# One transfer per expert for the bf16 weights, and one running sum in the fourth layer

### What is the reference?

```python
# second layer
sorted_inputs = jnp.take(x2d, token_idx, axis=0).astype(jnp.bfloat16)
layer_w0 = jax.lax.ragged_dot(sorted_inputs, gate_k, group_sizes, preferred_element_type=jnp.bfloat16)
layer_w1 = jax.lax.ragged_dot(sorted_inputs, up_k, group_sizes, preferred_element_type=jnp.bfloat16)
intermediate = jax.nn.silu(layer_w0) * layer_w1
expert_out = jax.lax.ragged_dot(intermediate, down_k, group_sizes, preferred_element_type=jnp.bfloat16)
out = jnp.einsum('tke,tk->te', unsorted, routing_weights.astype(jnp.float32))
...
# fourth layer
xg = jnp.zeros((E, C, D), x.dtype).at[e_s, pos_c].add(jnp.where(valid[:, None], x[tok_s], 0.0))
h = jax.nn.silu(jnp.einsum('ecd,efd->ecf', xg, w1)) * jnp.einsum('ecd,efd->ecf', xg, v1)
y = jnp.einsum('ecf,efd->ecd', h, w2)
yr = y[e_s, pos_c] * jnp.where(valid, w_s, 0.0)[:, None]
return jnp.zeros((T, D), x.dtype).at[tok_s].add(yr)
...
x = x + _L3_ffn_ref(...)
```

### Which lines change?

The bf16 gate, up and down weights of an expert lie side by side in one DRAM tensor, 128 rows of 2560 values; the 32 rows that the down weights lack are filled with zeros in the first stage. One DMA loads them, into one of 8 homes instead of 4, and the separate load of the down weights is gone in the second layer. A plan row's fields are put in another order, and SP and TensorE read only those that they use: SP three once for a tile of the second layer (before, four twice), TensorE two (before, four). In all layers SP asks for a tile's rows one tile ahead of its weights. In the fourth layer every addition goes onto the output rows themselves and waits for the one just before it; the second sum, its fill and `total_stage` are gone.

```diff
-EXPERT, HOME, OLD_HOME, FRESH = range(4)
+EXPERT, FRESH, HOME, OLD_HOME = range(4)
...
-    def read(self, eng, n):
-        row = self.plan[0:1, bass.ds(n, 1), :].rearrange("a n f -> a (n f)")
+    def __init__(self, nc, plan, r):
+        self.nc, self.plan, self.total, self.count = nc, plan, r.total, r.homes
+
+    def read(self, eng, n, first, last):
+        row = self.plan[0:1, bass.ds(n, 1), first:last + 1].rearrange("a n f -> a (n f)")
...
-        fields = self.read(eng, n)
-        return self.within(fields[EXPERT], self.total - 1), self.within(fields[HOME], RING - 1), self.within(fields[FRESH], 1)
+        expert, fresh, home = self.read(eng, n, EXPERT, HOME)
+        return self.within(expert, self.total - 1), self.within(home, self.count - 1), self.within(fresh, 1)
...
-        fields = self.read(eng, n)
-        return self.within(fields[HOME], RING - 1), self.within(fields[OLD_HOME], RING - 1)
+        home, old_home = self.read(eng, n, HOME, OLD_HOME)
+        return self.within(home, self.count - 1), self.within(old_home, self.count - 1)
...
-            sp.dma_start(sums[0][TOKENS:, :], blank[:, 0:DIM]).then_inc(filled, 16)
-            sp.dma_start(sums[1].rearrange("(a p) n -> p a n", p=r_out.tile),
-                         blank[:, 0:DIM].unsqueeze(1).broadcast_to([r_out.tile, TOKENS // r_out.tile + 1, DIM])).then_inc(filled, 16)
+            sp.dma_start(out_rows[TOKENS:, :], blank[:, 0:DIM]).then_inc(filled, 16)
...
-                    pool.wait_ge(filled, 48)
+                    pool.wait_ge(filled, 32)
...
-        wgu, wd = s.sb("wgu", [P, RING, CT, 2 * inner], dtype), s.sb("wd", [IP, RING, IC, DIM], dtype)
+        if d_dram is None:
+            both, split = s.sb("both", [P, r.homes, CT * 2 * inner + IC * DIM], dtype), CT * 2 * inner
+            wgu = both[:, :, 0:split].rearrange("p h (k n) -> p h k n", k=CT)
+            wd = both[0:IP, :, split:].rearrange("p h (k n) -> p h k n", k=IC)
+        else:
+            wgu, wd = s.sb("wgu", [P, RING, CT, 2 * inner], dtype), s.sb("wd", [IP, RING, IC, DIM], dtype)
...
+            def rows(t):
+
+                if sums is not None:
+                    after(sp, facts_kept, 2 * (t.n - RING + 1))
+                s.apart(sp, x_turned, t.n - RING + 1)
+                sp.dma_start(xg[t.j][:, :], x_rows[bass.ds(t.n * T, T), :]).then_inc(xg_in[t.j], 16)
+
+            rows(Tile(0, 0))
+
             def step(t, turn, k):
+                ahead = t.back(-1)
+                if ahead.exists(n_t):
+                    rows(ahead)
                 if t.exists(n_t):
-                    if planned:
+                    if d_dram is None:
+                        e, at, fresh = planned.load_of(sp, t.n)
+                        after(sp, gu_done, t.n - RING + 1)
+                        sp.dma_start(both[:, bass.ds(at, 1), :].rearrange("p a n -> p (a n)"),
+                                     gu_dram[bass.ds(e, 1), :, :].rearrange("e p n -> (e p) n"), cond=fresh).then_inc(gu_in[t.j], 16)
+                    elif planned:
                         e, at, fresh = planned.load_of(sp, t.n)
                         after(sp, gu_done, t.n - RING + 1)
                         sp.dma_start(whole(wgu, at), gu_dram[bass.ds(e, 1), :, :].rearrange("e p n -> (e p) n"), cond=fresh)\
                     else:
                         after(sp, gu_done, t.n - RING + 1)
                         sp.dma_start(whole(wgu, t.j), gu_dram[bass.ds(t.n, 1), :, :].rearrange("e p n -> (e p) n")).then_inc(gu_in[t.j], 16)
-                    if sums is not None:
-                        after(sp, facts_kept, 2 * (t.n - RING + 1))
-                    sp.dma_start(xg[t.j][:, :], x_rows[bass.ds(t.n * T, T), :]).then_inc(xg_in[t.j], 16)
...
                 d = t.back(2)
-                if d.exists(n_t):
+                if d_dram is not None and d.exists(n_t):
...
-                after(pool, summed[t.j % 2], 16 * (2 * t.q - 2 + t.j // 2 + 1))
+                after(pool, summed, 16 * (t.n - RING + 1))
                 after(pool, y_kept, t.n - RING + 1)
                 s.apart(pool, xg_in[t.j], 16 * (t.q + 1))
                 pool.tensor_copy(ids[t.j][:, :], xg[t.j][:, DIM:DIM + 1].bitcast(INT32)).then_inc(facts_kept, 1)
...
-                after(pool, summed[d.j % 2], 16 * (2 * d.q + d.j // 2))
+                after(pool, summed, 16 * d.n)
                 s.apart(pool, y_kept, d.n + 1)
-                pool.indirect_dma_start(sums[d.j % 2], bass.IndirectOffsetOnAxis(ap=ids[d.j][:, :], axis=0), y[d.j][:, :], None,
-                                        compute_op=ALU.add).then_inc(summed[d.j % 2], 16)
+                pool.indirect_dma_start(sums, bass.IndirectOffsetOnAxis(ap=ids[d.j][:, :], axis=0), y[d.j][:, :], None,
+                                        compute_op=ALU.add).then_inc(summed, 16)
...
-                pe.wait_ge(down_in[t.j], 16 * (t.q + 1))
+                if d_dram is not None:
+                    pe.wait_ge(down_in[t.j], 16 * (t.q + 1))
...
-                    after(dve, summed[t.j % 2], 16 * (2 * t.q - 2 + t.j // 2 + 1))
+                    after(dve, summed, 16 * (t.n - RING + 1))
...
-def total_stage(nc, name, sums, out_rows):
-
-    N, WIDE = 4, 4 * DIM
-    with Stage(nc, name) as s:
-        parts = [[s.sb(f"part{k}{j}", [P, WIDE]) for j in range(2)] for k in range(N)]
-        parts_in, added, stored = [s.sem(f"parts_in{k}") for k in range(N)], s.sem("added"), s.sem("stored")
-        rows = lambda t: t[0:TOKENS, :].rearrange("(p a) n -> p (a n)", p=P)
-        block = s.block()
-
-        def load(eng, j):
-            for k in range(N):
-                eng.dma_start(parts[k][j][:, :], rows(sums[j])[:, k * WIDE:(k + 1) * WIDE]).then_inc(parts_in[k], 16)
-
-        @block.scalar
-        def _(act):
-            load(act, 1)
-
-        @block.sync
-        def _(sp):
-            load(sp, 0)
-            for k in range(N):
-                sp.wait_ge(added, k + 1)
-                sp.dma_start(rows(out_rows)[:, k * WIDE:(k + 1) * WIDE], parts[k][0][:, :]).then_inc(stored, 16)
-            sp.wait_ge(stored, 16 * N)
-
-        @block.vector
-        def _(dve):
-            for k in range(N):
-                dve.wait_ge(parts_in[k], 32)
-                dve.tensor_tensor(parts[k][0][:, :], parts[k][0][:, :], parts[k][1][:, :], ALU.add).then_inc(added, 1)
...
-    r0, r1, r3 = Route(16, 17, 4, P), Route(64, 64, 8, P, seq_major=True), Route(64, 64, 8, 64, capacity=64, seq_major=True)
+    r0, r1, r3 = Route(16, 17, 4, P), Route(64, 64, 8, P, seq_major=True, homes=8), Route(64, 64, 8, 64, capacity=64, seq_major=True)
...
-    l1_gu, l1_dn = scratch("l1_gate_up_bf", l1_gate_up.shape, BF16), scratch("l1_down_bf", l1_down.shape, BF16)
+    experts, down_rows, split = l1_gate_up.shape[0], l1_down.shape[1], l1_gate_up.shape[2]
+    l1_w = scratch("l1_weights_bf", [experts, P, split + l1_down.shape[2]], BF16)
+    l1_gu, l1_dn, l1_pad = l1_w[:, :, 0:split], l1_w[:, 0:down_rows, split:], l1_w[:, down_rows:, split:]
...
+            pad, pad_ready, padded = s.sb("pad", [P - down_rows, l1_down.shape[2]], BF16), s.sem("pad_ready"), s.sem("padded")
...
                 sp.dma_start(xT[:, :], x).then_inc(x_in, 16)
+                sp.wait_ge(pad_ready, 1)
+                sp.dma_start(l1_pad.rearrange("e p n -> p e n"), pad[:, :].unsqueeze(1).broadcast_to([P - down_rows, experts, l1_down.shape[2]]))\
+                  .then_inc(padded, 16)
                 sp.wait_ge(constants_in, 48)
+                sp.wait_ge(padded, 16)
 
             @block.vector
             def _(dve):
+                dve.memset(pad[:, :], 0.0).then_inc(pad_ready, 1)
...
-                y_rows = sparse(s, 1, r1, BF16, 192, l1_router, l1_gu, l1_dn, slot_of, weight_of,
+                y_rows = sparse(s, 1, r1, BF16, 192, l1_router, l1_w, None, slot_of, weight_of,
                                 beside_send=lambda t: weights(t, ident_bf))
             chain_stage(nc, "chain", r1, r3, weights, xT, hT, ident, ident_bf, ones, before_seq, slot_of, weight_of, y_rows,
-                        ratios[1], ratios[2], l3_router, x_rows, sums)
-
-        tiles_stage(nc, "tiles3", r3, FP32, 192, ident, x_rows, None, l3_gate_up, l3_down, sums=sums)
-        total_stage(nc, "total", sums, out_rows)
+                        ratios[1], ratios[2], l3_router, x_rows, out_rows)
+
+        tiles_stage(nc, "tiles3", r3, FP32, 192, ident, x_rows, None, l3_gate_up, l3_down, sums=out_rows)
```

More of the change, by code:

```diff
@@ L381, with __init__ @@
 class Route:
-    def __init__(self, routed, total, top, tile, capacity=None, seq_major=False):
+    def __init__(self, routed, total, top, tile, capacity=None, seq_major=False, homes=4):
+        self.homes = homes
         self.routed, self.total, self.top, self.tile, self.capacity, self.seq_major = routed, total, top, tile, capacity, seq_major
@@ L399 @@
 LAG = 3
-EXPERT, HOME, OLD_HOME, FRESH = range(4)
+EXPERT, FRESH, HOME, OLD_HOME = range(4)
 class Planned:
```

(31 more changed lines are left out.)

### What did one profiled run look like?

How to read it: one execution, slowest core, us unless ns; L and a number is a source line. 1 busy time by engine, 2 the same in 40 slices (tenths; PEclk the granted TensorE clock), 3 DMA queues, 4 the chain that set the end, 5 groups by cost and what they waited for, 6 DMA issues and landing times. The chain is left out here.

```text
span 3684.0 us, 44959 instructions
## 1 busy us (share of the span) xinstructions
PE 1973.7 (54%) x8359; PEld 1057.9 (29%) x8360; DVE 2379.6 (65%) x3316; ACT 1064.4 (29%) x1935; POOL 1795.7 (49%) x1938
## 2 busy tenths in 40 slices
PE   0000003149999999951411077777544545449994
PEld 0000002125555555531211033333222323223331
DVE  5686885138888888855675377787667787722222
ACT  0001000024444444410111066665434444421110
POOL 0004551645555555546067355655667777533332
PEclk9999998579999999975655599998866666669997
DMA  8875778444344343236732265545382221129997
GB/s 214 197 174 124 154 148 306 172 157 147 118 153 134 134 166 110 79 100 179 308 113 111 89 193 173 158 150 181 110 237 87 74 61 47 31 80 281 279 278 241
DMA packets 233829, 575.43 MB, mean 156 GB/s; under 512 B 75469, under 2 KB 100686, under 8 KB 224916
## 3 DMA queue, kind: packets, MB, share of 16 engines
q1 hardware_dynamic: 148148, 330.42, 28.8%
q0 software_dynamic: 60976, 187.20, 17.4%
q10 hardware_dynamic: 24624, 56.90, 6.3%
HBM read 645.34 MB, written 298.04 MB: 256 GB/s over the span
## 5 line engine op out<-in xcount | busy, mean ns | idle before, releaser
L1447 PE MATMUL tiles_ps_g<-tiles_wgu,tiles_xgT 128*128 (+1 forms) x2056 | 618.5, 438 | 0.3
L1465 PE MATMUL tiles_ps_y<-tiles_wd,tiles_midT 128*128 (+2 forms) x1222 | 512.1, 536 | 5.8
L1862 POOL TENSOR_TENSOR all_hT<-all_hT 128x512 f32<-128x512 f32 x192 | 327.8, 1716 | 76.9 <-DVE all_hT L1801 69.4
L1447 PEld LDWEIGHTS tiles_ps_g<-tiles_wgu,tiles_xgT 128*128 128x128 f32 (+2 forms) x2056 | 282.7, 144 | 195.1 <-issue 83.1
L1489 ACT ACTIVATE tiles_xgT<-tiles_ps_x 128x512 bf16<-128x512 bf16 (+2 forms) x353 | 197.0, 558 | 480.0 <-PE tiles_ps_x L1435 479.7
L1414 POOL DMA_DIRECT2D l_y_rows<-tiles_y x289 | 164.3, 568 | 315.1 <-DVE tiles_y L1553 295.7
L732 POOL DMA_INDIRECT l_x_rows<-send_rows,send_picked x208 | 213.7, 1027 | 139.2 <-DVE send_picked L700 76.1
L1447 PE MATMUL tiles_ps_u<-tiles_wgu,tiles_xgT 128*128 x776 | 266.1, 486 | 0.0
L1539 DVE RECIPROCAL tiles_den<-tiles_den 128x192 bf16<-128x192 bf16 x192 | 259.8, 1353 | 6.6
L1465 PEld LDWEIGHTS tiles_ps_y<-tiles_wd,tiles_midT 128*128 128x128 f32 (+2 forms) x1222 | 170.4, 150 | 170.1 <-issue 148.8
L1501 ACT ACTIVATE tiles_sil<-tiles_ps_g 128x384 f32<-128x384 f32 (+1 forms) x161 | 68.2, 424 | 488.8 <-PE tiles_ps_u L1447 337.9
(11 more groups left out here) (303 smaller groups left out, 4605.6 us busy)
## 6 DMA issues: line engine op xcount, KB each, us to landing
tiles_wgu<-l_gate_up SPq DMA_DIRECT2D x97, 1536.0 KB
tiles_wd<-l_down SPq DMA_DIRECT2D x97, 768.0 KB
tiles_wgu<-l_gate_up_bf SPq DMA_DIRECT2D x192, 384.0 KB
l_x_rows<-route_zeros SPq DMA_DIRECT2D x24, 2048.0 KB, 29.8
tiles_wgu<-in_l_gate_up SPq DMA_DIRECT2D x64, 768.0 KB
tiles_wd<-l_down_bf SPq DMA_DIRECT2D x192, 192.0 KB
l_gate_up<-unpack_gate_up_out ACTq DMA_DIRECT2D x68, 384.0 KB
tiles_xg<-l_x_rows SPq DMA_DIRECT2D x97, 256.0 KB, 3.3
```

The costliest lines, as they stand in the source:

```text
L1447: last = pe.matmul(ps[b][:, 0:hi - lo], xgT[t.j][:, kt, :], home(wgu, at, kt)[:, lo:hi], start=kt == 0, stop=kt == CT - 1)
L1465: last = pe.matmul(ps_y[t.j % 2][:, :], midT[t.j][:, c, :], home(wd, at, c), start=c == 0, stop=c == IC - 1)
L1862: add = lambda a, b: pool.tensor_tensor(a, a, b, ALU.add).then_inc(self.sums, 1)
```

### How long did it take before?

| what | before |
|---|---|
| median of 3 runs | 3686.05 us (3685.31 to 3690.54) |
| the profiled execution, its time and its span | 3685.63 us, 3684.0 us |
| busy DVE, PE, POOL, ACT over the span | 65%, 54%, 49%, 29% |
| bf16 tiles of the second layer, one RECIPROCAL each (L1539) | x192, 1353 ns |
| SP in 2110:2640, waits for other engines | 6.4 us (L1368), 1.0 us (L1354) |
| float32 tiles of the fourth layer, PE a tile: L1435, L1447, L1456, L1465 | 0.46, 2.79, 0.32, 1.93 us |
| POOL L1392, waits for an addition's DMA | 17.8 us in 23 times |
| SP L883, the fill of `sums`, issued at 2669.86 | 35.08 us |
| DMA, GB/s in the first slice of 92.1 us | 214 |

### Did it help?

Slower: a run takes 0.82% more time than it did.

The changed kernel takes 3718.25 us (median of 4 runs, 3714.94 to 3721.29) against 3685.71 us: a ratio of 1.0082, 95% interval 1.0068 to 1.0096. The change makes the kernel slower. The profiled execution has a span of 3715.4 us, against 3684.0 us before.

What follows compares the result with a forecast made beforehand. Stages were summed, each with its own limit, SP then DVE pacing the bf16 tiles: 75 + 34 + 10 - 35 - 30 = 54 us less, giving 3632 us, range 3585 to 3688 us.

Steps and rivals of the forecast that it cites:

- the bf16 tiles: Second layer's 192 tiles: relieving SP brings each from 2.74 us to about 2.35 us, 75 us less.
- The fill of zeros: First stage: it ends only when 4 MB of zeros are written behind x on the same queue, 35 us more.
- five of eight field reads: Second layer's bf16 tiles: plan field reads the change takes from SP, besides one issue; part of the 75 us less.
- DVE's own round: Second layer's bf16 tiles: the pace once SP is relieved, read as 2.31 us between two reciprocals; about 2.35 us expected.
- The issue that the combined load saves: Second layer's bf16 tiles: one of SP's three issues goes, counted within the 75 us less.
- the combined load's landing: Second layer's bf16 tiles: the load has about 7 us to land and should not show.
- The fourth layer's single chain of additions: Fourth layer: each addition waits for the one before; 5.7 us a tile estimated, 64 x 0.5 = 30 us more.
- The tile's pace of about 5.2 us: Fourth layer: a tile's pace is about 5.2 us of TensorE work, against 4.4 us for an unloaded addition.
- The final total: End of the kernel: the total is gone, from 3650.13 to the span's end at 3684.0, 34 us less.
- The fill in the chain stage: Chain stage: dropping the unneeded fill gives perhaps 5 us.
- Fewer fields read in the first layer: First layer: fewer plan reads give perhaps another 5 us.
- The way to the other side: Fourth layer: loaded additions take 7 us, 115 us more, kernel near 3715 us; slower by over 0.2% given 0.10.

### Why was the prediction wrong?

The forecast was 54 us less; 33 us more were measured. The miss is in the main two terms: the bf16 tiles, 75 us forecast and 8.9 measured, and the first mix stage, nothing forecast and 35.6 us more measured. The fill of zeros, 15 us cheaper than forecast, took some of it back.

The main cause of the longer time is the packed DRAM tensor, at 36 us. A second cost is as large: the plan is read in part rows, 38 us in the bf16 tiles, but savings in the same tiles stand against it. With whole rows read again and nothing else changed the kernel took 3681.9 us, so either cost alone would have left it about as fast as before. The packed tensor puts an expert's gate and up and down weights side by side, so the DMAs that round them to bf16, issued by POOL in the first mix stage, write rows that are no longer adjacent. In a kernel with two loads a tile and no fill, going back to two contiguous tensors and nothing else took the time from 3715.8 to 3679.8 us, and that stage from 345.8 to 307.8 us; the same 37 MB went in 1,728 packets there and in 31,681 in the changed kernel. The prediction asked what the new layout did to the loads and did not ask who writes it: this term, 36 us, was not in the sum. The Trainium skill (DMA: Bandwidth & Descriptors, section Why a DMA increments its semaphore by 16 and not by 1) says that one descriptor moves one contiguous run; the packets' growth agrees. Its section SWDGE vs HWDGE vs iDMA says that for DMAs issued from GpSimd the cores of that engine compute the descriptors; by that, more of them cost POOL itself time, and the issues (1.64 us a pair instead of 1.06) agree. What POOL waits for in its two long stops, 23.3 us together, no trace shows.

The step that failed most in size was the bf16 tiles: SP's reads and issues were taken to set the pace, "five of eight field reads" were counted as saved, DVE's own round was taken to come next, and 75 us less were expected. 8.9 us were measured. Two things were wrong in it. First, a read was priced by its fields. It is one instruction, and a part of the row took longer than the whole (0.71 against 0.30 us on SP, 0.54 against 0.33 us on TensorE). With whole rows read and all else as changed, the bf16 tiles took 482.0 instead of 519.6 us and the kernel 3681.9 us. So the idea that plan reads matter was right, and its sign for this diff wrong. Second, what comes next behind SP is TensorE's own stream with its plan read, of which the prediction did not speak: in the changed kernel SP waits 65.1 us for TensorE in 430 us, and the 37.6 us are 0.20 us a tile, which is what TensorE's read lost and won. DVE's round of 2.31 us was not reached even with whole rows (482 us are 2.5 us a tile). That SP held the tiles before the change agrees with the traces: it hardly waited there (5.8 us in 430), and TensorE waited 87.9 us for rows that SP had asked for.

The issue that the combined load saves was part of the same 75 us. Its share was measured: two loads instead of one made the bf16 tiles 17.5 us longer, and SP then waited 1.1 us in 430. That the combined load's landing should not show came true, with 1.9 us of TensorE's waits put down to it in all. With whole rows read the tiles take 46.5 us less than before; what of that comes from the one plan read that SP is spared and from the eight homes was not tried alone.

The fill of zeros was sized at 35 us and cost 20, because the unpacking's first operation now starts 5.7 us after its first load and not 13.6 us, x being there already; without the fill the start was back at 283.1 us.

The fourth layer's single chain of additions was sized at 30 us, and tiles and tail grew by 28.6 us. The near match is in part luck. 5.2 of the 28.6 us are only the first result coming earlier; counted from SP's first issue of the stage, the last addition starts 23.2 us later than before (372.8 against 349.6 us). The mechanism is right at the tail: 9.3 us, with additions 4.4 us apart, and with two sums put back the tail is again 2.1 us. In the tiles it is only part. Counted from the same issue, the last result comes after 347.4 us before the change, 354.5 with two sums and early rows, 361.5 in the changed kernel (355.9 to 362.2 in five traces with one sum and early rows), and 390.0 with one sum and the rows asked for as before. So asking for the rows ahead, which the prediction put at nothing, cost about 7 us with two sums, as nothing else in that stage tells the two kernels apart, and with one sum it spared more than it cost. These are single executions, and the one with 390.0 us took 9.8 us more than the median of its kernel. So with the old order of rows one sum costs some 33 to 43 us in the tiles. The tile's pace of about 5.2 us was read rightly (5.22 us from result to result before the change), though the four times of TensorE listed for a tile (0.46, 2.79, 0.32 and 1.93 us) add up to 5.50 us, as their spans overlap.

The final total was sized at 34 us and gave 33.7. The fill in the chain stage was sized at 5 us and can't be seen: the stretch gave 7.9 us, but 5.2 of them are the early first result, and the rest of the stretch took 642.5 us with the fill put back and 640.6 to 642.8 us without it. Fewer fields read in the first layer gave nothing for 5, its tiles took 797.5 us in every trace. The way to the other side that was named, loaded additions of 7 us, isn't what happened, though its time, 3715 us, lies near.

### What carries over to other kernels?

A new layout has a writer as well as a reader: before two tensors are packed into one, look up which engine writes them, in how many contiguous runs, and what else that engine does meanwhile. Price a read by instructions and their measured durations, not by values, and look at every engine that makes it. When the engine that never waits is relieved, look up in the trace which engine comes next; here it was TensorE with a read of its own, and not DVE, whose round had been read off two quick tiles. Undo the change in one line (the whole row read, the tensors apart) and see which stretch moves.

### What did the runs show of the hardware that was not expected?

Reading four adjacent int32 values of SBUF into registers took 0.30 us on SyncE and 0.33 us on TensorE; three of the four took 0.71 us, and two 0.54 us. Rounding DMAs issued by GpSimd took 0.55 and 0.51 us to issue when they wrote contiguous memory and 0.67 and 0.98 us for rows of 3 KB and 2 KB at a pitch of 5 KB, and GpSimd stood still twice ahead of such an issue, for 15.4 and 7.9 us, with no cause that the traces show.
